# Semaphore updates of TensorE moved from the last matmul to a drain instruction, in a GNN kernel with fused node and edge stages

## The diff under test

Where a group of matmuls or transposes carried a semaphore update on its last instruction, the update now sits on a drain instruction issued behind that group. This is done in the node step (six groups per tile), in the source stage (seven per edge tile, and one group of transposes ahead), in the destination stage (four), in the attention layers (the logits, the three groups of the fused aggregation, the border columns and three of the four softmax groups) and in the output stage (two). Updates in the setup, and that of one softmax group, stay on their matmul. No data, shape, wait or order is changed.

```diff
@@ node_pe @@
                 for j in range(J):
                     mm = nc.tensor.transpose(bank[0][:, j * P:(j + 1) * P], xr[:, k, j, :], ident[:, :])
-                mm.then_inc(pe_xT, 1)
+                pe.drain().then_inc(pe_xT, 1)
...
                         mm = nc.tensor.matmul(bank[2][:, j * P:(j + 1) * P], h2T[:, k, j * P:(j + 1) * P], ws_s[:, 2, :],
                                               start=False, stop=j == J - 1)
-                    mm.then_inc(pe_z, 1)
+                    pe.drain().then_inc(pe_z, 1)
...
-                    mm.then_inc(pe_y, 1)
+                    pe.drain().then_inc(pe_y, 1)
...
-                nc.tensor.matmul(bank[0][:, :], ws_s[:, 0, :], x1T[:, k, :], start=True, stop=True).then_inc(pe_h1, 1)
+                nc.tensor.matmul(bank[0][:, :], ws_s[:, 0, :], x1T[:, k, :], start=True, stop=True)
+                pe.drain().then_inc(pe_h1, 1)
...
-                mm.then_inc(pe_x1T, 1)
+                pe.drain().then_inc(pe_x1T, 1)
...
-                nc.tensor.matmul(bank[1][:, :], ws_s[:, 1, :], h1T[:, k, :], start=True, stop=True).then_inc(pe_h2, 1)
+                nc.tensor.matmul(bank[1][:, :], ws_s[:, 1, :], h1T[:, k, :], start=True, stop=True)
+                pe.drain().then_inc(pe_h2, 1)
@@ source stage: s_wt once, s_e[0] to s_e[6] per edge tile, all in this form @@
-                    mm.then_inc(s_e[1], 1)
+                    pe.drain().then_inc(s_e[1], 1)
...
@@ destination stage: t_e[0] to t_e[3] per edge tile @@
-                    mm.then_inc(t_e[1], 1)
+                    pe.drain().then_inc(t_e[1], 1)
...
@@ output stage: b_e[0], b_e[1] per edge tile @@
-                    mm.then_inc(b_e[0], 1)
+                    pe.drain().then_inc(b_e[0], 1)
...
@@ attention layers: s_cols, soft_pe (three of four), a_e, b_e[1], b_e[0], b_e[2] @@
-                        nc.tensor.transpose(bank[7][0:n, 0:P], logit_c[:, c:c + n], ident[:, :]).then_inc(soft_pe, 1)
+                        nc.tensor.transpose(bank[7][0:n, 0:P], logit_c[:, c:c + n], ident[:, :])
+                        pe.drain().then_inc(soft_pe, 1)
...
-                        mm.then_inc(a_e, 1)
+                        pe.drain().then_inc(a_e, 1)
```

More of the change, by code:

```diff
@@ L1078, in src_step @@
                         mm = nc.tensor.transpose(bank[7][:, k * HC:(k + 1) * HC], vd[:, k, :], ident[0:HC, 0:HC])
-                    mm.then_inc(s_wt, 1)
+                    pe.drain().then_inc(s_wt, 1)
                 if i == 0:
@@ L1091, in src_step @@
                         mm = nc.tensor.transpose(bank[3][:, j * P:(j + 1) * P], er[:, k, j, 0:D], ident[:, :])
-                    mm.then_inc(s_e[0], 1)
+                    pe.drain().then_inc(s_e[0], 1)
                 if on(3):
@@ L1099, in src_step @@
                         mm = nc.tensor.transpose(bank[6][:, j * P:(j + 1) * P], e1[:, k, j, :], ident[:, :])
-                    mm.then_inc(s_e[3], 1)
+                    pe.drain().then_inc(s_e[3], 1)
                 if on(4):
@@ L1105, in src_step @@
                         pe.wait_ge(s_a[3], count(0, t - 1))
-                    nc.tensor.matmul(bank[7][:, :], ws_s[:, 0, :], e1T[:, k, :], start=True, stop=True).then_inc(s_e[4], 1)
+                    nc.tensor.matmul(bank[7][:, :], ws_s[:, 0, :], e1T[:, k, :], start=True, stop=True)
+                    pe.drain().then_inc(s_e[4], 1)
                 if on(1):
@@ L1126, in src_step @@
                         mm = nc.tensor.matmul(bank[5][:, c], seT[:, k, c], w2a_s[:, :], start=True, stop=True)
-                    mm.then_inc(s_e[2], 1)
+                    pe.drain().then_inc(s_e[2], 1)
                 if on(5):
@@ L1135, in src_step @@
                         mm = nc.tensor.transpose(bank[3][:, j * P:(j + 1) * P], g1T[:, k, j * P:(j + 1) * P], ident[:, :])
-                    mm.then_inc(s_e[5], 1)
+                    pe.drain().then_inc(s_e[5], 1)
                 node_pe(pe, *node)
@@ L1147, in src_step @@
                                               start=False, stop=j == J - 1)
-                    mm.then_inc(s_e[6], 1)
+                    pe.drain().then_inc(s_e[6], 1)
             edge_node_steps(src_step, SRC_FIRST, SRC_LAST, SRC_NODES, src_nodes)
@@ L1161, in transposes @@
                             mm = nc.tensor.transpose(bank[7][:, j * P:(j + 1) * P], e1[:, k, j, :], ident[:, :])
-                        mm.then_inc(t_e[3], 1)
+                        pe.drain().then_inc(t_e[3], 1)
                     if on(2):
@@ L1169, in transposes @@
                             mm = nc.tensor.transpose(bank[3][:, j * P:(j + 1) * P], er[:, k4, j, 0:D], ident[:, :])
-                        mm.then_inc(t_e[0], 1)
+                        pe.drain().then_inc(t_e[0], 1)
                 if node_runs(*node):
@@ L1195, in dst_step @@
                         mm = nc.tensor.matmul(bank[5][:, c], g1T[:, k, c], w2b_s[:, :], start=False, stop=True)
-                    mm.then_inc(t_e[2], 1)
+                    pe.drain().then_inc(t_e[2], 1)
             edge_node_steps(dst_step, FIRST, DST_LAST, DST_NODES, dst_nodes)
@@ L1230, in out_step @@
                                               wv_s[:, l, :], start=False, stop=j == J - 1)
-                    mm.then_inc(b_e[1], 1)
+                    pe.drain().then_inc(b_e[1], 1)
             for l in range(LAYERS):
@@ L1242, in layer_step @@
                                                   a_s[:, l, :], start=True, stop=True)
-                        mm.then_inc(s_cols, 1)
+                        pe.drain().then_inc(s_cols, 1)
                     if i == 0:
@@ L1259, in layer_step @@
                                                   start=True, stop=True)
-                        mm.then_inc(soft_pe, 1)
+                        pe.drain().then_inc(soft_pe, 1)
                     g = group_of(i, 8)
@@ L1272, in layer_step @@
                         pe.wait_ge(soft_dve, soft_count(l, g, 5, 6))
-                        nc.tensor.transpose(bank[7][:, 0:P], lane_a[:, :], ident[:, :]).then_inc(soft_pe, 1)
+                        nc.tensor.transpose(bank[7][:, 0:P], lane_a[:, :], ident[:, :])
+                        pe.drain().then_inc(soft_pe, 1)
                     if on(2):
@@ L1289, in layer_step @@
                         pe.wait_ge(b_v[1], count(b0 * 4, t, 4))
-                        nc.tensor.matmul(row_bank(t)[:, :], wv_s[:, l, :], g1T[:, t % 2, :], start=False, stop=True).then_inc(b_e[1], 1)
+                        nc.tensor.matmul(row_bank(t)[:, :], wv_s[:, l, :], g1T[:, t % 2, :], start=False, stop=True)
+                        pe.drain().then_inc(b_e[1], 1)
                     if fused and on(LAG):
@@ L1308, in layer_step @@
                                                      ident[:, :])
-                        mm.then_inc(b_e[2], 1)
+                        pe.drain().then_inc(b_e[2], 1)
                     if fused and on(LAG):
```

## The program it belongs to

```python
def _L0(h, w, src, dst, W1, b1, W2):
    m = jnp.concatenate([h[src], w], axis=1)
    tmp = relu(m @ W1.T + b1)
    h_N = segment_sum(tmp, dst, N_NODES)
    return relu(jnp.concatenate([h, h_N], axis=1) @ W2.T)

def _transformer_conv(x, src, dst, Wq, bq, Wk, bk, Wv, bv, Ws, bs):
    q, k, v, skip = x @ Wq + bq, x @ Wk + bk, x @ Wv + bv, x @ Ws + bs
    logits = sum(q[dst] * k[src], -1) / sqrt(d)
    e = exp(logits - segment_max(logits, dst)[dst])
    alpha = e / maximum(segment_sum(e, dst)[dst], 1e-16)
    return segment_sum(alpha[:, None] * v[src], dst) + skip

x = layernorm(x + _L0(x, edge_attr_3, src, dst, W1, b1, W2))
h = x
for l in range(3):
    h = _transformer_conv(h, src, dst, Wq[l], ...)
    if l < 2: h = relu(h)
x = layernorm(x + h)
```

## The kernel as it stood

| | us |
|---|---|
| median of 3 executions, not profiled | 2320.84 (2320.15 to 2327.81) |
| span of the profiled execution | 3124.4 |
| TensorE busy in the profiled execution | 2349.5 |
| VectorE busy | 2010.0 |
| ScalarE busy | 1691.4 |
| GpSimd busy | 1329.4 |

### Profiler output for the unedited kernel

The page is one execution under the profiler, slowest core; times in us unless marked ns, Lnnn a source line. Parts: engine busy times, 40 slices in busy tenths (PEclk is TensorE's granted clock), DMA queues, the critical chain, the costliest instruction groups (busy, mean ns, idle before and its releaser), DMA issues. The chain is left out here.

```text
span 3124.4 us, 52277 instructions
## 1 busy us (share of the span) xinstructions
PE 2349.5 (75%) x14280; PEld 1818.2 (58%) x14280; DVE 2010.0 (64%) x9892; ACT 1691.4 (54%) x3960; POOL 1329.4 (43%) x1381
## 2 busy tenths in 40 slices
PE   5777777776877777777776877777978777888863
PEld 4556666665666666656555555555656555666653
DVE  6545555555866766677655756655757776888863
ACT  2555555555656655565433554433645554677762
POOL 3433344432255554533554224555044444045455
PEclk9888889898988998988888988888988998899986
DMA  8454445544444444434555644555634344455442
GB/s 110 140 126 130 135 132 148 142 139 130 137 129 134 126 129 130 120 104 122 143 166 159 178 133 130 148 163 166 176 116 121 121 121 124 119 161 158 136 138 71
DMA packets 563583, 422.63 MB, mean 135 GB/s; under 512 B 82484, under 2 KB 490464, under 8 KB 563295
## 3 DMA queue, kind: packets, MB, share of 16 engines
q1 hardware_dynamic: 518959, 330.25, 36.9%
q0 software_dynamic: 43904, 88.44, 10.7%
q10 hardware_dynamic: 432, 0.60, 0.1%
HBM read 225.91 MB, written 194.74 MB: 135 GB/s over the span
## 5 line engine op out<-in xcount | busy, mean ns | idle before, releaser
L1005 POOL DMA_INDIRECT er<-u,slot_rows x588 | 566.7, 964 | 758.3 <-DMA hs_d<-er 374.2
L999 POOL DMA_INDIRECT found_rows<-table_d,chunk_i x196 | 193.4, 987 | 465.7 <-DVE chunk_i L1584 413.6
L407 PE MATMUL bank<-x1T,ws_s 128*128 128x512 f32 x392 | 226.8, 662 | 154.1 <-ACT xT L432 136.8
L466 ACT ACTIVATE ob<-zb,fbias,ri 128x128 f32<-128x128 f32 x784 | 320.9, 484 | 2.4 <-DMA out_rows<-ob 2.4
L432 ACT ACTIVATE xT<-bank 128x512 f32<-128x512 f32 x196 | 116.9, 596 | 360.4 <-remote 234.6
L424 PE MATMUL bank<-h1T,ws_s 128*128 128x512 f32 x392 | 247.3, 717 | 69.9 <-DVE yb L527 42.0
L519 DVE TENSOR_TENSOR zb<-bank,x 128x512 f32<-128x512 f32 x196 | 134.9, 688 | 255.3 <-remote 130.0
L1052 POOL DMA_INDIRECT out_rows<-hT,logit_c x196 | 193.5, 987 | 245.9 <-issue 245.6
L1005 POOL DMA_INDIRECT er<-in_x,dst_all x196 | 186.7, 953 | 247.9 <-issue 232.8
L1845 DVE CUSTOM_DVE_ANT_0 junk<-bank,er 128x129 f32<-128x129 f32 x588 | 136.0, 287 | 224.0 <-issue 172.7
L743 DVE SCALAR_TENSOR_TENSOR g1T<-bseg,g1T,bank 128x128 f32<-128x128 uint8 x567 | 196.6, 347 | 128.9 <-remote 71.4
(11 more groups left out here) (251 smaller groups left out, 5908.6 us busy)
## 6 DMA issues: line engine op xcount, KB each, us to landing
xr<-in_x SPq DMA_DIRECT2D x196, 256.0 KB
u<-e SPq DMA_DIRECT2D x196, 256.0 KB
out_rows<-ob SPq DMA_DIRECT2D x196, 256.0 KB
hs_d<-er SPq DMA_DIRECT2D x147, 256.0 KB
u<-r SPq DMA_DIRECT2D x98, 256.0 KB
hr<-hs_d SPq DMA_DIRECT2D x98, 256.0 KB
bseg<-seg_d SPq DMA_DIRECT2D x147, 128.0 KB
msg_d<-mrow SPq DMA_DIRECT2D x49, 256.0 KB
```

The costliest lines, as they stand in the source:

```text
L407: nc.tensor.matmul(bank[0][:, :], ws_s[:, 0, :], x1T[:, k, :], start=True, stop=True).then_inc(pe_h1, 1)
L466: op = nc.scalar.activation(ob[:, k, j, :], zb[:, u % 4, j, :], ACT.Identity, scale=ri[:, u % 4, 0, j:j + 1], bias=fbias[:, u % 4, j:j + 1])
L999: gp.indirect_dma_start(found_rows[:, k, j, :], None, table_d, bass.IndirectOffsetOnAxis(chunk_i[:, c], 0)).then_inc(rank_in[k], 16)
L1005: gp.indirect_dma_start(er[:, t % 4, j, 0:D], None, rows, bass.IndirectOffsetOnAxis(ids[:, t * J + j:t * J + j + 1], 0)).then_inc(done[t % ...
```

## On the chip

Run time went up by 33.2%.

The changed kernel takes 3095.3 us (median of 4 executions, 3088.9 to 3099.7); the kernel before takes 2321.4 us beside it. The ratio is 1.332, with a 95% interval of 1.329 to 1.335: the change costs 774 us, 0.33 us for each of the 2,321 instructions that it adds. The forecast, 2620 us with 2370 to 2860, had the direction and fell short by more than half of the loss.

What follows compares the result with a forecast made beforehand. The prediction took TensorE as nearest to full, VectorE close behind. About 2,320 drains at 0.27 us cost 626 us; waits and slack leave an estimated 300 us, so 2620 us, 8 times in 10 between 2370 and 2860 us.

Steps and rivals of the forecast that it cites:

- TensorE bounds the kernel: Whole kernel: TensorE is nearest to full, busy 2349.5 us in the profiled execution against 2320.84 us timed, VectorE 2010.0 us.
- TensorE is the fullest engine in every stage: Every stage the change touches: TensorE is the engine nearest to being full, with VectorE close behind.
- a drain holds the next weight load until the last matmul has ended: Behind each drained group: 0.16 us of tail and 0.11 us of load exposed, 0.27 us per drain, 626 us for all.
- half of the price would be hidden: All 2,320 drains: waits and TensorE's remaining slack hide part of 626 us, leaving an estimated 300 us.
- a quarter of the drains before a wait: All drained groups: about a quarter of the drains stand before a wait that hides their cost.
- 150 us of slack: Timed execution: slack that TensorE still has takes some 150 us more of the drains' cost.
- a late update might make the change a gain: Copy after L366: a drain publishes a late-seen update at once, saving waits (136.8 us); near 2220 us, chance of faster 0.08.

## Afterwards

### Why the prediction was wrong in size

**The main cause of the 774 us is that each of 2,321 drains stops the flow from one group of matmuls to the next, on an engine that is the bound of the kernel.** With the drains kept and only the updates put back on the matmuls the kernel took 3070 us, so the drains carry all but 25 to 31 us of the loss. With drains in the node step alone it took 2700.5 us, 373 us for 1,176 drains that take about 512 us from TensorE, and 516 us of ordinary TensorE work put into the same step without any drain cost 381 to 386 us.

**That TensorE bounds the kernel** was right for the whole. That TensorE is the fullest engine in every stage was not. With the node step's transposes doubled and no drains, TensorE was busy for 2218.4 us of a span of 2405.5 us; less the 172 us that were added, about 2046 of 2321 us remain for the kernel before. VectorE, with 2012 us there, did not hold the time: when the work added to TensorE grew from 172 to 516 us, the time grew by some 300 us, with VectorE's work as it was. In the last 206 us of the span of 2405.5 us, in the output stage, VectorE was busy for 159 us and TensorE for 146.

**That a drain holds the next weight load until the last matmul has ended** was right in kind, and its price was the first step that failed. The prediction priced a drain at 0.27 us: 0.16 us for the tail of the last matmul, which the next group used to overlap, and 0.11 us for the weight load that used to run ahead. In the changed kernel the node step's six drains take 2.61 us, 0.44 us each, 512 us in 196 tiles: one node step took 7.22 us, against 4.61 us in the kernel with doubled transposes and no drains, less the added ones. The pair that the prediction had read, the third dense layer (L380) and the product with `w2a_s` (L393), shows where it went: L393 used to start 0.16 us before L380's modelled end and now starts 0.24 us after it, 0.40 us in all. Its first weight load after the change:

```profile
605.24 0.97 PEld L393 LDWEIGHTS bank<-w2a_s,xT 128*128 128x128 f32 x8 [0.40 <-issue]
```

The tail of 0.16 us was right. The weight load, put at 0.11 us, leads its matmul by only 0.03 us (605.27 - 605.24). What the prediction lacked is 0.21 us between L380's end (605.03) and that load, in which nothing runs, and 0.07 us by which the group itself runs longer where it used to flow in (L393 1.06 to 1.13 us). Of the gap 0.07 us is what a second drain adds; what the rest is stays open. The gap could not be read from the trace before, as no drain stood in it; only the overlap could. The Trainium skill, "TensorE: Matmul & The Clock Gate", section "Step-by-step: what each phase is for", says that the end of one matmul overlaps the filling for the next, and that this is why matmuls in a row are closer together than one alone takes; the 0.16 us, read against a modelled end, agree with it in kind.

**That half of the price would be hidden** was the second step that failed. The prediction took 626 us and let 300 remain: a quarter of the drains before a wait, and 150 us of slack besides. These terms leave 320 us, not 300, and no row stood behind either. In the node step 73% of the price showed (373 of 512 us). What is hidden there is near the quarter alone, and 516 us of ordinary work, without any drain, lost about as much (130 to 135 us); so the waits that hide drains seem to be that same slack, which the further 150 us counted a second time. By this step's numbers, an estimate for the whole is 2,321 x 0.44 x 0.73 = 745 us, near the measured 774. It takes the drains of all stages at the price of the node step; the others were not priced one by one. With only the price mended, and 300 of 626 us left as forecast, the loss would be about 490 us, and with only the hiding mended about 457 us: it takes both.

**That a late update might make the change a gain** rested on one profiled execution that was unlike the timed ones. In the trace before, ScalarE copied the transposes of the input (L366) 2.55 us after their end, and TensorE waited 136.8 us for such copies. In the kernel with doubled transposes, whose updates also sit on the matmul, that wait is 5.1 us in all, and in a node step of it in which TensorE never idles ScalarE starts 0.03 us after L366's end (501.87 + 1.04, the copy at 502.94). In the changed kernel it starts 0.05 us after it (602.91 + 0.63, the copy at 603.59): there was no delay for a drain to remove.

ScalarE's copy, start us and duration us, first with the doubled transposes, then after the change:

```profile
502.94 0.60 ACT L432 ACTIVATE xT<-bank 128x512 f32<-128x512 f32 x1 [0.28 <-PE bank L366]
```

```profile
603.59 0.60 ACT L434 ACTIVATE xT<-bank 128x512 f32<-128x512 f32 x1 [0.26 <-PEq L367]
```

### What to carry to other kernels

Leave a semaphore update on the last matmul of its group: in the node step with doubled transposes no gap stands behind any such group, and the next weight load and matmul run on over it. A drain behind a group costs the overlap of the two groups, a gap and a slower start of the next group, here 0.44 us each time in the node step. With TensorE about 88% full before, 73% of that showed in the time. Before reading idle times from a profile, compare its span with the timed executions. Here it was longer by a third, its idle times weren't those of the timed kernel, and a variant with a little more work gave a profile that agreed with its own times.

### What the runs showed that was not expected

The profiled execution of the kernel before took 3124.4 us against 2321 us, and the profiled executions of the changed kernel and of the five others that were run agree with the timed ones within 0.4%: 3090.3 and 3095.3 us for the change, 2405.5 and 2413.5 us with the transposes doubled, 2711.8 and 2713.6 us with the most ordinary work. The granted clock of TensorE was 0.881 of full speed in the profiled execution of the kernel before, 0.968 to 0.978 in seven of its timed ones, and 0.976 with the transposes doubled. In the timeline of that one profiled execution there are stretches in which single matmuls start 0.7 to 1.4 us apart, and wait for nothing that the trace shows:

```profile
507.38 0.31 PE L366 MATMUL bank<-ident,xr 128*128 128x128 f32 x1 [0.46 <-issue]
508.80 0.59 PE L377 MATMUL bank<-biases,parts 96*128 96x512 bf16 x1 [1.11 <-issue]
510.19 0.37 PE L380 MATMUL bank<-ws_s,h2T 128*128 128x128 f32 x1 [0.80 <-issue]
511.60 0.78 PE L380 MATMUL bank<-ws_s,h2T 128*128 128x128 f32 x2 [1.05 <-issue]
```

What held the instructions back in that one execution stays open; it was not tried. The two kernels with more TensorE work and no drains don't show it in the one profiled execution of each, so the density of TensorE's instructions alone doesn't explain it.
